# Gate products of the second pass made unit by unit, both halves of the channels from one row half, instead of in pairs on two row halves

## The chip, the cores and the metric

One NeuronCore of a Trainium2 chip runs the whole kernel. The metric is device microseconds of one execution; the kernel before takes 1087.93 us, the median of 3 runs (1086.52 to 1091.54).

## The reference, cut to what matters

One layer of a graph network over 6250 tokens of 256 channels. After a layer norm (`xn`) two branches are added to `x`, then a mixture of experts.

```python
# mix branch (linear attention with a gate)
out  = q @ (softmax(k over tokens)^T v)          # per head of 32 channels
gate = sigmoid(gelu(xn @ Wg1 + bg1) @ Wg2 + bg2) # 256 -> 64 -> 256
mix  = (out * gate) @ Wproj + bproj
x = x + gnn(xn, src, dst) + mix                  # gnn: gathered rows, softmax over 4 heads
x = x + experts(layernorm(x))                    # 8 experts, top 2, 256 -> 1024 -> 256
```

The change concerns the second product of the gate, `gelu(...) @ Wg2`, whose contraction has only 64 rows.

## The kernel before

Tokens are cut into 49 tiles of 128. Pass 1 turns x, makes the projections and the 64 gate channels of each tile (tile HGT: seven tiles of a group side by side, the first four on the upper 64 partitions and the last three on the lower 64), the keys, and the context of the attention. The context is folded into one matrix m1. **Pass 2** then runs over 14 units: each group of seven tiles gives a unit of four tiles (512 columns, even number u) and one of three (384 columns, odd u). The last stage sends each token to its two experts through the DRAM table `slots`, in 105 expert tiles.

The program of each engine is written out by hand, and semaphores join them; within an engine the order of the code is the order of execution. For a unit u of pass 2:

- TensorE `gate(g, f)` (L1327, both units of group g for channel half f; banks 0 and 1), `mixed(u)` (m1 times the turned x, banks 2 and 3, L1194), `proj(u)` (the projection of the unit's og tile, banks 4 to 7, L1194), each one unit later.
- ScalarE `gates(g, f)` (the tanh that makes a sigmoid, L623), `spreads` (squares for the second layer norm, L629), `norms` (the normalised rows, L640).
- VectorE `gated(u)` (og = (tanh + 1) x mixed, L951), `new_rows` (x plus projection, L960), `scales2` (L966 to L969), and between them the gnn branch for a batch of five tiles: `head_logits` (L841 to L847), which waits for gathered rows, `head_mix` (L855 to L865), `add_rows` (L879). In units 6 and 7 it also chooses the experts of the first 11 tiles, up to a scan (L1024); TensorE then counts the positions (L1377 to L1381).
- GpSimd gathers the rows (L457, L460), raises the variances to the power -1/2 (L410) and scatters finished rows into `slots` (L472). The scatters wait for those powers of later and later units.
- SyncE loads the second-layer weights of the experts (L276), stores each finished unit (L311), and, between the stores of units 12 and 13, loads the rows of the first two expert tiles (L292 to L294) and the first-layer weights of the second (L285).

A gate bank is free when its tanh has been taken (semaphore `b_sg`), a tanh buffer when its og product is made (`b_og`), and banks 2 and 3 likewise (`b_og`). `gate_no(u, f)` turns unit and half into the count at which a gate is done; the counts follow the order (0,0), (1,0), (0,1), (1,1) of (unit, half) in a group. The tanh of odd units goes to the space of two weights no longer needed (`wk_sb`, `wqT_sb`), so that both units of a group have buffers of their own.

Of the kernel before, what the change touches and what calls it, by code (L numbers as in the profile page):

```python
# [5 lines left out]
P = 128  # L6
# [4 lines left out]
NK = C // P  # L11
GT = 7
# [3 lines left out]
GH = C // 4  # L16
# [24 lines left out]
def gps_layer(nc, x, edges, wk, wqT, wv, wgnn, attn, wproj, bproj, vecs, wg1, bg1, wg2,  # L41
# [3 lines left out]
    ACT = mybir.ActivationFunctionType  # L45
# [3 lines left out]
    with ExitStack() as ctx:  # L49
# [16 lines left out]
        HGT = sb("HGT", [P, NG, 4 * P])  # L66
# [17 lines left out]
        og = kall[:, 0:2048].rearrange("p (u f n) -> p u f n", u=2, f=NK)  # L84
        sg = kall[:, 2048:3072].rearrange("p (f n) -> p f n", f=NK)
# [22 lines left out]
        wk_sb = sb("wk_sb", [P, NK, C])  # L108
        c2T = wk_sb
        wqT_sb = sb("wqT_sb", [P, NK, C])  # L110

        sgs = [[sg[:, f, :] for f in range(NK)], [w[:, :, :].rearrange("p k c -> p (k c)") for w in (wk_sb, wqT_sb)]]
        wpx = sb("wpx", [P, NK, C + LX])
        wg2_sb = sb("wg2_sb", [P, C])
        ident, onesC = sb("ident", [P, P]), sb("onesC", [P, P])
# [12 lines left out]
        vec = sb("vec", [P, 3, NK])  # L128
# [39 lines left out]
        half = sb("half", [P, 1])  # L168
        bank = [ctx.enter_context(nc.psum_tensor(f"bank{b}", [P, 512], fp32)) for b in range(8)]

        def sems(prefix, names):
# [21 lines left out]
        b_gate, b_out, b_sg, b_og, b_proj, b_x2, b_var, b_va, b_va2, b_rs, b_rr, b_nb, b_lg, b_xf = sems(  # L193
            "b", "gate out sg og proj x2 var va va2 rs rr nb lg xf")
# [18 lines left out]
        UNITS = [(t, min(t + 4, (g + 1) * GT)) for g in range(NG) for t in (g * GT, g * GT + 4)]  # L213
# [25 lines left out]

        def stored(b, j):  # L240
            return 16 * len([v for v in range(NU) if UNITS[v][0] < b and v % 2 == j])

        def gate_no(u, f):
            return 4 * (u // 2) + 2 * f + u % 2 + 1

        def pairs(engine, a, b, step):
            with engine.Fori(a // 2, b // 2) as i:
# [271 lines left out]
        def _(act):  # L519
# [92 lines left out]
            act.wait_ge(c_m1, 1)  # L612
            nc.scalar.copy(m1[:, 0, :], bank[7][:, 0:C]).then_inc(c_m1c, 1)


            def gates(g, f):
                for j in range(2):
                    u = 2 * g + j
                    n = (UNITS[u][1] - UNITS[u][0]) * P
                    act.wait_ge(b_gate, gate_no(u, f))  # L620
                    if g >= 1:
                        act.wait_ge(b_og, 2 * (u - 2) + f + 1)
                    nc.scalar.activation(sgs[j][f][:, 0:n], bank[j][:, 0:n], ACT.Tanh, bias=vec[:, 2, f:f + 1], scale=0.5).then_inc(b_sg, 1)  # L623

            def spreads(t):
                act.wait_ge(b_x2, t + 1)
# [33 lines left out]
            def expert(t):  # L660
                return act.value_load(te[0:1, ds(t, 1)], min_val=0, max_val=NE - 1)

            gates(0, 0)
            for u in range(NU + 2):
                if u < NU and u % 2 == 0:
                    gates(u // 2, 1)
                if u < NU - 1 and u % 2 == 1:
                    gates(u // 2 + 1, 0)
                if u in B_ALPHA:
                    alphas(B_ALPHA[u])  # L670
                if 1 <= u <= NU:
                    a, b = UNITS[u - 1]
                    for t in range(a, b):
                        spreads(t)
                if u == NU + 1:
                    act.wait_ge(l_f, 3 * 16)
                    act.wait_ge(s_list, 1)
                    rows(0, 0, expert(0))
                    rows(1, 1, expert(1))
                for v in range(SCALED[u - 1] if u else 0, SCALED[u]):  # L680
                    norms(v)
                if u in COUNTED:
                    odds(COUNTED[u])
# [45 lines left out]
        def _(dve):  # L729
# [213 lines left out]
            def gated(u):  # L943
                a, b = UNITS[u]
                n = (b - a) * P
                for f in range(NK):
                    dve.wait_ge(b_out, 2 * u + f + 1)
                    dve.wait_ge(b_sg, gate_no(u, f))
                    if u >= 2:
                        dve.wait_ge(b_proj, UNITS[u - 2][1])  # L950
                    nc.vector.scalar_tensor_tensor(out=og[:, u % 2, f, 0:n], in0=sgs[u % 2][f][:, 0:n], scalar=1.0, in1=bank[2 + f][:, 0:n],  # L951
                                                   op0=ALU.add, op1=ALU.mult).then_inc(b_og, 1)

            def new_rows(t):
# [226 lines left out]
        def _(pe):  # L1181
# [134 lines left out]
                                          start=(t == 0), stop=(t == NT - 1))  # L1316
                mm.then_inc(k_ctx, 1)


            def gate(g, f):  # L1320
                for j in range(2):
                    u = 2 * g + j
                    n = (UNITS[u][1] - UNITS[u][0]) * P
                    rows = slice(j * GH, (j + 1) * GH)
                    if g or f:
                        pe.wait_ge(b_sg, gate_no(u, f - 1) if f else gate_no(u - 2, 1))
                    nc.tensor.matmul(bank[j][:, 0:n], wg2_sb[rows, f * P:(f + 1) * P], HGT[rows, g, 0:n],  # L1327
                                     start=True, stop=True).then_inc(b_gate, 1)

            def mixed(u):  # L1330
# [14 lines left out]
                        pe.wait_ge(b_x2, t - 3)  # L1345
                    summed(bank[4 + t % 4][:, 0:C + LX], lambda f: og[:, u % 2, f, (t - a) * P:(t - a + 1) * P], lambda f: wpx[:, f, :], b_proj)

            gate(0, 0)
            pe.wait_ge(c_c2, NK)
            for k in range(NK):  # L1350
                for f in range(NK):
# [32 lines left out]
                mm.then_inc(s_pos, 1)  # L1384

            for u in range(NU + 1):
                if u < NU and u % 2 == 0:
                    gate(u // 2, 1)
                if u < NU:
                    mixed(u)  # L1390
                if u < NU - 1 and u % 2 == 1:
                    gate(u // 2 + 1, 0)
                if u >= 1:
                    proj(u - 1)
                if u in COUNTED:
                    pe.wait_ge(b_og, 2 * u + 1)
                    counted(COUNTED[u])
# [107 lines left out]
```

## Time and profile before

| | |
|---|---|
| median of 3 runs | 1087.93 us |
| profiled execution | 1090.21 us, its span 1088.4 us |
| TensorE busy | 1042.6 us (96%), mean granted clock 0.977 |
| ScalarE, VectorE, GpSimd busy | 46%, 36%, 42% |
| gate products, 512 columns (L1327) | 28 records, 17.6 us busy |
| gate products, 384 columns (L1327) | 28 records, 14.9 us busy |

The span runs from the first to the last instruction; the time of an execution has a little around it. A matmul in fp32 stands in the trace as two records, one for each of two passes, so 28 matmuls of L1327 give 56 records; in time order neighbours are merged, and a merged row names the shape of the first. "PEld" is the loading of weights into TensorE. In brackets stands how long the engine was idle before the row, and for whom.

### The profile page before, as it was taken

How to read it: one execution, taken by the hardware profiler on the slowest of the kernel's cores; microseconds unless marked ns; L12 is line 12 of the kernel's file. 1: busy time of each engine (PE TensorE's matmuls, PEld its weight loads, DVE VectorE, ACT ScalarE, POOL GpSimd, SP SyncE). 2: the span in 40 equal slices, each digit the busy share in tenths (PEclk: the TensorE clock that was granted, in tenths of full speed). 3: DMA queues.
4: the chain of work that ended last, by engine and by line, in shares of the span. 5: the costliest groups of instructions: out<-in, count | busy, mean ns of one | idle time of the engine just before them, and what ended most of it. 6: DMA issues, size and time to landing. Idle time of an engine off the chain costs nothing.

```text
span 1088.4 us, 25575 instructions
## 1 busy us (share of the span) xinstructions
PE 1042.6 (96%) x6224; PEld 908.1 (83%) x6225; DVE 395.8 (36%) x1370; ACT 503.9 (46%) x1418; POOL 452.7 (42%) x377
## 2 busy tenths in 40 slices
PE   7999989888997999999999999999999999999996
PEld 5667868454556999999999999999999999999995
DVE  4562586567664553222222222222222222222221
ACT  2666541225676454444444444444444444444441
POOL 2644768785561776666224222221222222112222
PEclk9999999789898999999999999999999999999998
DMA  9233112344376988888777766666766666776662
GB/s 291 89 111 101 47 50 56 121 150 148 137 250 200 259 248 239 246 245 247 193 193 205 206 179 181 188 190 193 192 187 185 180 182 186 192 193 191 187 180 32
DMA packets 145415, 191.85 MB, mean 176 GB/s; under 512 B 92160, under 2 KB 125312, under 8 KB 130784
## 3 DMA queue, kind: packets, MB, share of 16 engines
q1 hardware_dynamic: 104880, 155.68, 46.3%
q0 software_dynamic: 24128, 35.42, 14.3%
q10 hardware_dynamic: 16368, 0.30, 1.2%
q8 instruction: 16, 0.26, 0.1%
q14 instruction: 23, 0.19, 0.1%
HBM read 149.25 MB, written 42.09 MB: 176 GB/s over the span
## 4 chain that ended last, share of the span: by engine, by line
PE 77%; POOL 10%; issue 4%; DVE 4%; DMA 3%; ACT 1%; SPq 1%; POOLq 0%; ACTq 0%; DVEq 0%
PE bank L1406 34%; PE bank L1417 33%; PE bank L1194 8%; POOL RING L457 4%; POOL RING L460 3%; POOL slots L472 2%; POOL KX L410 1%; PE bank L1189 1%; DMA RING<-al_table,edges_i 1%; DMA al_table<-KX 1%; DMA slots<-X,KX 1%; DVE RING L861 1%; SPq L294 0%; DMA X<-x_in 0%; DVE X L879 0%
## 5 line engine op out<-in xcount | busy, mean ns | idle before, releaser
L1417 PE MATMUL bank<-KX,HGT 128*128 x1680 | 379.9, 379 | 2.6 <-ACT HGT L690 2.6
L499 POOL DMA_INDIRECT rows_out<-RING,GM x105 | 163.4, 1556 | 481.1 <-DMA rows_out<-RING,GM 421.0
L690 ACT ACTIVATE HGT<-bank,GM 128x128 f32<-128x128 f32 x840 | 228.6, 383 | 284.9 <-PE bank L1406 284.8
L1417 PEld LDWEIGHTS bank<-KX,HGT 128*128 128x128 f32 x1680 | 311.3, 190 | 40.8 <-issue 2.8
L1141 DVE TENSOR_TENSOR RING<-bank,KX 128x256 f32<-128x256 f32 x105 | 44.6, 425 | 535.1 <-PE bank L1417 522.6
L1406 PEld LDWEIGHTS bank<-RING,GM 128*128 128x128 f32 x1696 | 199.6, 194 | 10.0 <-issue 7.4
L1406 PE MATMUL bank<-RING,GM 128*128 128x128 f32 x1696 | 200.1, 277 | 7.0 <-issue 7.0
L1406 PEld LDWEIGHTS bank<-RING,X 128*128 128x128 f32 x1664 | 193.8, 192 | 2.9 <-issue 0.4
L1406 PE MATMUL bank<-RING,X 128*128 128x128 f32 x1664 | 194.3, 275 | 0.2 <-DMA X<-w_in 0.2
L656 ACT ACTIVATE RING<-RING,GM 128x128 f32<-128x128 f32 x210 | 105.4, 604 | 104.0 <-issue 102.3
L472 POOL DMA_INDIRECT slots<-X,KX x98 | 96.8, 987 | 32.4 <-issue 23.9
L1194 PE MATMUL bank<-wa,KX 128*128 128x373 f32 x196 | 68.9, 491 | 0.0
L457 POOL DMA_INDIRECT RING<-xt_table,edges_i x49 | 55.7, 1136 | 23.0 <-issue 13.6
L460 POOL DMA_INDIRECT RING<-al_table,edges_i x49 | 56.2, 1147 | 14.9 <-issue 14.9
L1194 PE MATMUL bank<-KX 128*128 128x512 f32 (+2 forms) x116 | 52.1, 598 | 1.9 <-DVE KX L951 1.9
L1194 PEld LDWEIGHTS bank<-wa,KX 128*128 128x128 f32 x196 | 36.2, 196 | 18.1 <-issue 1.7
L1107 DVE STREAM_TRANSPOSE RING<-RING 128x256 f32<-128x256 f32 x105 | 46.0, 438 | 13.1 <-DMA RING<-slots 13.1
L1194 PEld LDWEIGHTS bank<-KX 128*128 128x128 f32 x116 | 23.8, 215 | 29.0 <-issue 19.2
L1194 PEld LDWEIGHTS bank<-wpx,KX 128*128 128x128 f32 x196 | 36.7, 190 | 13.5 <-issue 7.1
L1194 PE MATMUL bank<-wpx,KX 128*128 128x265 f32 x196 | 46.6, 389 | 0.0
L1315 PE MATMUL bank<-X,KX 128*128 128x258 f32 x196 | 44.6, 391 | 1.5 <-ACT KX L606 1.5
L1315 PEld LDWEIGHTS bank<-X,KX 128*128 128x128 f32 x196 | 38.2, 195 | 7.8 <-issue 1.7
(241 smaller groups left out, 805.2 us busy)
## 6 DMA issues: line engine op xcount, KB each, us to landing
GM<-w_in SPq DMA_DIRECT2D x53, 1024.0 KB
X<-w_in SPq DMA_DIRECT2D x52, 1024.0 KB
RING<-slots SPq DMA_DIRECT2D x420, 32.0 KB
KX<-w_in SPq DMA_DIRECT2D x8, 1024.0 KB, 5.4
xt_table<-KX SPq DMA_DIRECT2D x7, 1036.0 KB, 4.7
X<-x_in SPq DMA_DIRECT2D x6, 896.0 KB, 11.1
rows_out<-X SPq DMA_DIRECT2D x7, 512.0 KB, 3.1
rows_out<-X SPq DMA_DIRECT2D x7, 384.0 KB, 3.2
```

The lines of the kernel that those rows point to most:

```text
L457: nc.gpsimd.indirect_dma_start(out=ring[:, s, 0:ROW], out_offset=None, in_=xt_table, in_offset=bass.IndirectOffsetOnAxis(ap=edges_i[:, 2 * ...
L460: nc.gpsimd.indirect_dma_start(out=ring[:, s, ROW:TAB], out_offset=None, in_=al_table, in_offset=bass.IndirectOffsetOnAxis(ap=edges_i[:, 2 ...
L472: nc.gpsimd.indirect_dma_start(out=slots[:, :], out_offset=bass.IndirectOffsetOnAxis(ap=slot_i[:, t, k:k + 1], axis=0), in_=x4[:, t, :], i ...
L499: nc.gpsimd.indirect_dma_start(out=out, out_offset=bass.IndirectOffsetOnAxis(ap=idx[:, u:u + 1], axis=0), in_=yw[:, u, :], in_offset=None, ...
L656: last = nc.scalar.activation(dst, src, ACT.Identity, scale=flng_sb[:, ds(e + k * NE, 1)], bias=flnb_sb[:, ds(e + k * NE, 1)])
L690: last = nc.scalar.activation(hidT[:, u, c * P:(c + 1) * P], bank[4 + 2 * u + c // HC][:, ds(c % HC * P, P)], ACT.Gelu, bias=b1_sb[:, ds(e ...
L1107: nc.vector.transpose(xq[:, u, :], xr[:, u, :]).then_inc(f_x, 1)
L1141: nc.vector.tensor_tensor(y1, bank[1 + u][:, 0:C], b2_all[:, ds(e * C, C)], ALU.add).then_inc(f_y1, 1)
L1194: mm = nc.tensor.matmul(out, lhs(k), rhs(k), start=(k == 0), stop=(k == NK - 1))
L1315: mm = nc.tensor.matmul(bank[4 + f][:, 0:2 + C], kall[:, t * C + f * P:t * C + (f + 1) * P], xe[:, t, 0:2 + C], start=(t == 0), stop=(t == ...
L1406: mm = nc.tensor.matmul(bank[4 + 2 * u + c // HC][:, c % HC * P:(c % HC + 1) * P], w1_tile[u][:, k * HID + c * P:k * HID + (c + 1) * P], x ...
L1417: mm = nc.tensor.matmul(bank[1 + u][:, 0:C], hidT[:, u, c * P:(c + 1) * P], w2_all[:, ds(e * (2 * HC * C) + c * C, C)], start=(c == 0), st ...
```

## The change

`gate(u)` makes both channel halves f of one unit, into banks 0 and 1. The two products use the same 64 rows of the array. The gate of unit 0 stands whole before the context chain, that of any later unit right before its `mixed(u)`. The tanh follows the same order, into one buffer for each f, which is free when the product of the unit before is made; the extra buffers and `gate_no` go. All engines count in the order (u, f).

```diff
-            def gates(g, f):
-                for j in range(2):
-                    u = 2 * g + j
-                    n = (UNITS[u][1] - UNITS[u][0]) * P
-                    act.wait_ge(b_gate, gate_no(u, f))
-                    if g >= 1:
-                        act.wait_ge(b_og, 2 * (u - 2) + f + 1)
-                    nc.scalar.activation(sgs[j][f][:, 0:n], bank[j][:, 0:n], ACT.Tanh, bias=vec[:, 2, f:f + 1], scale=0.5).then_inc(b_sg, 1)
+            def gates(u):
+                a, b = UNITS[u]
+                n = (b - a) * P
+                for f in range(NK):
+                    act.wait_ge(b_gate, 2 * u + f + 1)
+                    if u >= 1:
+                        act.wait_ge(b_og, 2 * (u - 1) + f + 1)
+                    nc.scalar.activation(sg[:, f, 0:n], bank[f][:, 0:n], ACT.Tanh, bias=vec[:, 2, f:f + 1], scale=0.5).then_inc(b_sg, 1)
...
-            gates(0, 0)
             for u in range(NU + 2):
-                if u < NU and u % 2 == 0:
-                    gates(u // 2, 1)
-                if u < NU - 1 and u % 2 == 1:
-                    gates(u // 2 + 1, 0)
+                if u < NU:
+                    gates(u)
...
-                    dve.wait_ge(b_sg, gate_no(u, f))
+                    dve.wait_ge(b_sg, 2 * u + f + 1)
...
-            def gate(g, f):
-                for j in range(2):
-                    u = 2 * g + j
-                    n = (UNITS[u][1] - UNITS[u][0]) * P
-                    rows = slice(j * GH, (j + 1) * GH)
-                    if g or f:
-                        pe.wait_ge(b_sg, gate_no(u, f - 1) if f else gate_no(u - 2, 1))
-                    nc.tensor.matmul(bank[j][:, 0:n], wg2_sb[rows, f * P:(f + 1) * P], HGT[rows, g, 0:n],
+            def gate(u):
+                a, b = UNITS[u]
+                g, half, n = a // GT, a % GT // 4, (b - a) * P
+                rows = slice(half * GH, (half + 1) * GH)
+                for f in range(NK):
+                    if u >= 1:
+                        pe.wait_ge(b_sg, 2 * (u - 1) + f + 1)
+                    nc.tensor.matmul(bank[f][:, 0:n], wg2_sb[rows, f * P:(f + 1) * P], HGT[rows, g, 0:n],
                                      start=True, stop=True).then_inc(b_gate, 1)
...
-            gate(0, 0)
+            gate(0)
...
             for u in range(NU + 1):
-                if u < NU and u % 2 == 0:
-                    gate(u // 2, 1)
+                if u >= 1 and u < NU:
+                    gate(u)
                 if u < NU:
                     mixed(u)
-                if u < NU - 1 and u % 2 == 1:
-                    gate(u // 2 + 1, 0)
                 if u >= 1:
                     proj(u - 1)
```

The places where instructions move are shown below as they stand in the program.

TensorE before, from the start of pass 2 to unit 2 (bank<-KX are mixed products, bank<-wpx,KX projections, bank<-HGT,wg_sb gate products; 128x512 belongs to a four-tile unit, 128x384 to a three-tile unit):

```order
L1365 MATMUL bank<-KX,wqT_sb 128x128 x4
L1327 MATMUL bank<-HGT,wg_sb 128x512
L1327 MATMUL bank<-HGT,wg_sb 128x384
L1194 MATMUL bank<-KX 128x512 x4
L1194 MATMUL bank<-KX 128x384 x4
L1327 MATMUL bank<-HGT,wg_sb 128x512
L1327 MATMUL bank<-HGT,wg_sb 128x384
L1194 MATMUL bank<-wpx,KX 128x265 x8
L1327 MATMUL bank<-HGT,wg_sb 128x512
L1327 MATMUL bank<-HGT,wg_sb 128x384
L1194 MATMUL bank<-KX 128x512 x4
L1194 MATMUL bank<-wpx,KX 128x265 x6
```

The same stretch of TensorE after the change:

```order
L1355 MATMUL bank<-KX,wqT_sb 128x128 x4
L1185 MATMUL bank<-KX 128x512 x4
L1317 MATMUL bank<-HGT,wg_sb 128x384 x2
L1185 MATMUL bank<-KX 128x384 x4
L1185 MATMUL bank<-wpx,KX 128x265 x8
L1317 MATMUL bank<-HGT,wg_sb 128x512 x2
L1185 MATMUL bank<-KX 128x512 x4
L1185 MATMUL bank<-wpx,KX 128x265 x6
```

No gate product stands between the context chain and unit 0's mixed products any more, and each later unit has a block of two products of its own size ahead of its mixed products, where before a block held one product of each unit of the group.

ScalarE before, in the rounds of units 3 and 4, which first take the tanh of units 4 and 5 for the first channel half and then that for the second (with the semaphores that an instruction waits for; KX is the tanh buffer of even units, wk_sb and wqT_sb those of odd ones):

```order
L623 ACTIVATE KX<-bank0,vec 128x512 [waits b_og,b_gate]
L623 ACTIVATE wk_sb<-bank1,vec 128x384 [waits b_og,b_gate]
L596 ACTIVATE HGS<-HGS 128x20 [waits g_sub]
L629 ACTIVATE KX,mv<-X 128x256 [waits b_var,b_x2] x4
L623 ACTIVATE KX<-bank0,vec 128x512 [waits b_og,b_gate]
L623 ACTIVATE wqT_sb<-bank1,vec 128x384 [waits b_og,b_gate]
L629 ACTIVATE KX,mv<-X 128x256 [waits b_var,b_x2] x3
L640 ACTIVATE X<-X,mv,KX 128x2x4x32 [waits b_outd0,b_nb]
```

The same place of ScalarE after:

```order
L617 ACTIVATE KX<-bank0,vec 128x384 [waits b_og,b_gate]
L617 ACTIVATE KX<-bank1,vec 128x384 [waits b_og,b_gate]
L591 ACTIVATE HGS<-HGS 128x20 [waits g_sub]
L623 ACTIVATE KX,mv<-X 128x256 [waits b_var,b_x2] x4
L617 ACTIVATE KX<-bank0,vec 128x512 [waits b_og,b_gate]
L617 ACTIVATE KX<-bank1,vec 128x512 [waits b_og,b_gate]
L623 ACTIVATE KX,mv<-X 128x256 [waits b_var,b_x2] x3
L634 ACTIVATE X<-X,mv,KX 128x2x4x32 [waits b_outd0,b_nb]
```

The number and the places of the tanh in ScalarE's queue are the same; which unit each serves has changed. The second pair of before belongs to units 4 and 5, that of after to unit 4 alone.

## Rows read from the trace of the kernel before

**Rows 1.** pass 2 and the experts by stage: PE, PEld, DVE, ACT, POOL, clock, DMA, GB/s.
```profile
188.90:324.50 135.60, 120.69 (x391) 70.95 (x390) 89.04 (x277) 66.53 (x170) 92.75 (x93) 0.89 0.49 161
...
343.90:1088.40 744.50, 733.69 (x4996) 689.66 (x4996) 192.37 (x731) 335.06 (x1044) 245.75 (x189) 0.99 0.71 196
```

**Rows 2.** TensorE in order of time, 200 to 250 us (start, us, engine, line, what).
```profile
200.76 2.04 PE L1327 MATMUL bank<-HGT,wg_sb 64*128 64x512 f32 x4 [1.14 <-ACT KX L623]
...
210.54 1.12 PE L1327 MATMUL bank<-HGT,wg_sb 64*128 64x512 f32 x4
211.59 3.85 PE L1194 MATMUL bank<-wpx,KX 128*128 128x265 f32 x16
215.37 1.12 PE L1327 MATMUL bank<-HGT,wg_sb 64*128 64x512 f32 x4
216.43 3.70 PE L1194 MATMUL bank<-KX 128*128 128x512 f32 x8
219.96 2.85 PE L1194 MATMUL bank<-wpx,KX 128*128 128x265 f32 x12
...
234.15 1.65 PE L1327 MATMUL bank<-HGT,wg_sb 64*128 64x384 f32 x2 [2.87 <-ACT wk_sb L623]
235.72 5.87 PE L1194 MATMUL bank<-KX 128*128 128x512 f32 x8
```

**Rows 3.** granted TensorE clock (PEclk) in three short stretches.
```profile
233.00:234.00 1.00, 0.00 (x0) 0.65 0.41 133
281.00:282.00 1.00, 1.00 (x4) 0.96 0.30 108
334.00:336.00 2.00, 2.00 (x12) 0.57 0.96 352
```

**Rows 4.** VectorE in order of time, at its two waits for a gather.
```profile
232.11 0.18 DVE L841 TENSOR_TENSOR HGS<-RING 128x20 f32<-128x20 f32 x1 [5.93 <-DMA RING<-al_table,edges_i]
...
232.86 0.55 DVE L951 SCALAR_TENSOR_TENSOR KX<-wk_sb,bank 128x384 f32<-128x384 f32 x1
...
259.49 0.17 DVE L841 TENSOR_TENSOR HGS<-RING 128x16 f32<-128x16 f32 x1 [2.25 <-DMA RING<-al_table,edges_i]
```

**Rows 5.** TensorE in order of time, 246 to 345 us.
```profile
260.98 2.85 PE L1194 MATMUL bank<-KX 128*128 128x384 f32 x8 [1.92 <-DVE KX L951]
...
273.31 0.70 PE L1377 MATMUL bank<-KX 128*128 128x88 f32 x2 [4.66 <-DVE KX L1024]
...
274.67 2.07 PE L1327 MATMUL bank<-HGT,wg_sb 64*128 64x512 f32 x4
276.68 5.87 PE L1194 MATMUL bank<-KX 128*128 128x512 f32 x8
...
307.39 1.91 PE L1327 MATMUL bank<-HGT,wg_sb 64*128 64x512 f32 x4
```

**Rows 6.** GpSimd in order of time, where the scatters begin to run through.
```profile
286.96 2.52 POOL L410 TENSOR_TENSOR KX<-KX,half 128x6 f32<-128x6 f32 x1 [2.00 <-DVE KX L969]
```

**Rows 7.** the chain that ended last, at the last of those scatters.
```profile
316.56 6.57 DMA slots<-X,KX
```

**Rows 8.** all engines and SyncE's queue in order of time, 318 to 350 us.
```profile
322.35 0.39 SPq L311 DMA_DIRECT2D rows_out<-X  x1
...
324.14 6.58 SPq L294 DMA_DIRECT2D RING<-slots  x8
...
331.48 5.82 PE L1406 MATMUL bank<-RING,GM 128*128 128x128 f32 x32 [7.00 <-issue]
331.49 0.36 SPq L285 DMA_DIRECT2D X<-w_in  x1
...
338.41 1.88 ACT L640 ACTIVATE X<-X,mv,KX 128x256 f32<-128x256 f32 x3 [4.53 <-issue]
...
343.95 3.72 PE L1417 MATMUL bank<-KX,HGT 128*128 x16 [2.64 <-ACT HGT L690]
```

**Rows 9.** SyncE's waits between 190 and 345 us (total, times, longest).
```profile
SPq L292 <- DMA slots<-X,KX: 0.4, 1, 0.4
```

More of the change, by code:

```diff
@@ L110, in gps_layer @@
         wqT_sb = sb("wqT_sb", [P, NK, C])
-        sgs = [[sg[:, f, :] for f in range(NK)], [w[:, :, :].rearrange("p k c -> p (k c)") for w in (wk_sb, wqT_sb)]]
         wpx = sb("wpx", [P, NK, C + LX])
@@ L241, in stored @@
             return 16 * len([v for v in range(NU) if UNITS[v][0] < b and v % 2 == j])
-        def gate_no(u, f):
-            return 4 * (u // 2) + 2 * f + u % 2 + 1
         def pairs(engine, a, b, step):
@@ L947, in gated @@
                     dve.wait_ge(b_out, 2 * u + f + 1)
-                    dve.wait_ge(b_sg, gate_no(u, f))
+                    dve.wait_ge(b_sg, 2 * u + f + 1)
                     if u >= 2:
                         dve.wait_ge(b_proj, UNITS[u - 2][1])
-                    nc.vector.scalar_tensor_tensor(out=og[:, u % 2, f, 0:n], in0=sgs[u % 2][f][:, 0:n], scalar=1.0, in1=bank[2 + f][:, 0:n],
+                    nc.vector.scalar_tensor_tensor(out=og[:, u % 2, f, 0:n], in0=sg[:, f, 0:n], scalar=1.0, in1=bank[2 + f][:, 0:n],
                                                    op0=ALU.add, op1=ALU.mult).then_inc(b_og, 1)
```

## The prediction

> **What bounds the kernel now.** I read the stages first, then TensorE's order of time through the second pass, then the waits of the engines that feed it. Pass 2 lies between 188.9 and 324.5 us. TensorE is busy for 120.69 of its 135.6 us, so most of it is TensorE's, with some 15 us of holes [rows 1]. The 744.5 us from 343.9 on (the experts) are TensorE's almost without a hole (733.69 busy). The change can move only when the experts start.
>
> A group of seven tiles costs TensorE, start to start, 3.53 us for the mixed products of a four-tile unit (216.43 to 219.96), 2.69 for the projections of a three-tile unit (219.96 to 222.65), 3.78 for those of a four-tile unit (211.59 to 215.37), by its columns 2.65 for the mixed products of a three-tile unit, and 1.05 for each pair of gate products (210.54 to 211.59) [rows 2]. The holes are three. Before 234.15 a gate pair waits 2.87 us for ScalarE's tanh [rows 2]; that tanh had waited for VectorE, which stood 5.93 us for the rows that the gather fetches and made the og tile (the gated sum) only at 232.86 [rows 4]. Before 260.98 unit 7's mixed product waits 1.92 us for VectorE, again after a gather (2.25 us at 259.49) [rows 4, 5]. Before 273.31 the routing count waits 4.66 us for VectorE's scan [rows 5]. The first and the third hole also drop the granted clock from 2.4 to 1.2 GHz [rows 3]: the mixed products after them take 5.87 us instead of 3.70 [rows 2, 5].
>
> How pass 2 hands over: GpSimd scatters the first tiles without a pause from 286.96, released by unit 7's statistics (VectorE L969), and the last scatter, issued at 316.56, lands at 323.13 [rows 6, 7]. SyncE, in program order, stores unit 12 (322.35), waits for the scatter (only 0.4 us), issues eight loads from 324.14, then expert weights at 331.49, and the store of unit 13 stands right behind them [rows 8, 9]. ScalarE's last normalisation waits for that store (338.41); the gelu and the first second-layer product (343.95) follow [rows 8].
>
> **The change, part by part.** *Count of instructions.* 28 gate matmuls (56 records), 28 tanh and 28 og products before and after; shapes of tanh and og products are the same. ScalarE and VectorE do the same work. What moves is pairing and place.
>
> *Gate blocks.* A full-speed pass of 512 columns takes 0.43 us (3.53 us for eight), one of 384 about 0.32 [rows 2]. A pair of before has two passes of each, 1.49 us if queued, and takes 1.05: the two row halves run side by side, 0.86 for the longer and 0.19 of bubble. After, both products of a unit use the same half, so I count them in a row: 4 x 0.43 + 0.19 = 1.91 us for a four-tile unit, 4 x 0.32 + 0.19 = 1.48 for a three-tile unit. A group goes from 2.10 to 3.39, +1.29 us; over seven groups +9.0. Bounds: without bubble 1.72 and 1.28; with the bubble at each product 2.10 and 1.68.
>
> The Trainium skill bears on this ("TensorE: Matmul & The Clock Gate", Part 3: Packing small matmuls): products in distinct row groups run concurrently, with about 4 ns more for a second tile, and a small-K product alone takes as long as a full one. By that rule a pair would be 0.86 us, where the row says 1.05, and a group would lose 1.28 us, the same difference within 0.01.
>
> *Up to unit 4.* Unit 0's two products stand before the context chain, where there was idle time; at 200.76 a cold pair of 2.04 us and a 1.14 us wait leave the path [rows 2]. With the clock coming back at about the same time, that is a lead of some 1.3 us. Between there and unit 4's mixed product, gates of units 1 to 4 (6.78) replace five pairs (5.25): +1.5. Without its stall (2.87) and the cold excess of its pair (0.5), before would have started unit 4's mixed product at 232.3 instead of 235.72 [rows 2]; after arrives at 232.5. The gates no longer wait for the late tanh; the mixed product itself now waits for unit 3's og tile, ready at 232.86 + 0.55 = 233.4 [rows 4], at most 1.2 us sooner if the gathers follow VectorE's earlier start. So the wait is at most 0.9 us. A stall of 1.92 us left the clock alone, one of 2.87 did not [rows 2, 3, 5], so the clock should stay, and TensorE is 4.5 to 5 us ahead when unit 4's mixed products end.
>
> *Units 5 to 7.* The lead is paid back: +2.8 us for gates 5 to 7 (4.87 against two pairs, 2.10), about 0.3 at unit 5 for VectorE, and about 1.2 and 0.7 us at gates 6 and 7, which wait for a tanh that stands in ScalarE's queue behind the normalisations (0.63 us a tile, up to seven tiles [rows 8]). TensorE then reaches unit 7's mixed product at about 259, as before its 1.92 us of waiting, and meets the gather of the last batch: VectorE's wait ends at 259.49 [rows 4] whatever TensorE did; GpSimd issues the gathers one after the other. Unit 7's mixed product starts at 259.9 to 260.9 instead of 260.98; I take a lead of 0.5 us, since the gathers start after VectorE's head mix, which gains a little.
>
> *The count.* The chain from there to the scan (273.31) is VectorE's, so TensorE is there 0.5 us sooner too, after a longer idle time; the clock will be low again. Now unit 8's gates follow: cold, 4 x 0.86 + 0.3 = 3.7 us instead of 2.0 (274.67 to 276.68) [rows 5]. Before, the clock rose at 281.0, 7.7 us after work began [rows 3]. After 273.31 - 0.5 and 1.36 of counting the gates end at 277.85, the mixed products run 2.65 us at the low level until 280.5, and end at 282.7 against 282.4. So unit 7's statistics, and with them the scatters, move by +0.3. After the hole that ends at 331.48 the clock was up again between 334 and 336, some 4.2 us after work began by the mean of that stretch [rows 3, 8]; with that here it would be -1.4; with the upper gate cost +0.9.
>
> *Units 9 to 13.* No hole is left to hide in; before, only the last pair shows a delay (1.91 us busy at 307.39 instead of 1.12 [rows 2, 5]). After: 3 x 1.48 + 2 x 1.91 = 8.26. Before: 4 x 1.05 + 0.8 = 5.0. So +3.3 (2.3 to 4.3 by the bounds). The end of pass 2 on TensorE comes 3.6 us later, at 328.
>
> *What that costs.* Expert work of tile 0 may start 3.6 us later without harm: TensorE has 2.6 us idle before 343.95 and also waits for weights [rows 8]. But SyncE's store of unit 12 waits for unit 12's rows, also 3.6 us later (322.35 to 325.9), and has only 0.4 us of slack against the scatter [rows 8, 9]; eight loads, the weights, the store of unit 13, the last normalisation and the gelu all follow in a row. So the experts start 3.6 - 0.4 = 3.2 us later. **The sum: 0.3 + 3.3 - 0.4 = +3.2 us**; bounds -1.4 + 2.3 - 0.4 = +0.5 and 0.9 + 4.3 - 0.4 = +4.8.
>
> The profiled execution took 1090.21 us (span 1088.4 and 1.8 around it); with the sum it would be 1093.4. It is 2.3 above the median of 1087.93 that I forecast against: 1091.1.
>
> **Rivals.**
> *A: the holes absorb nothing.* If each stall stays as long as it is, because VectorE's chain and the gathers are pushed back with TensorE, the whole +9.0 shows, less 0.4: 1096.5. For it: ScalarE's tanh behind normalisations can hold gates 6 and 7, and every og tile of a unit must be used before its tanh buffer is free, half a group sooner than before. Against: both stalls end at gathers that GpSimd paces. It decides if the gather's landing moves with TensorE by more than 2 us. Chance 0.12. This is the rival on the other side of the bound (slower by over 0.5%, 5.4 us).
> *B: an early clock.* The count's cold stretch is half as long and unit 7 comes 1.4 us sooner; 1089.4. Before had the longest of its cold stretches there. Chance 0.15.
> *C: products on one half do not pipeline.* Each gate block costs 2.10 or 1.68. Units 9 to 13 add 1.0 us, unit 8 0.4: 1092.5. For it: the bubble of 0.19 may be two exposed weight loads. Chance 0.10.
> *D: the gates cost nothing more*, products on one half overlapping as on two: units 9 to 13 save 0.4 us, unit 8 1.7, and SyncE then waits for the scatter, which comes 1.7 sooner: about 1086. Against: passes of full-height products queue, 0.43 us each [rows 2]. Chance 0.03.
> *E: a real gain.* If the count's wait shrank too (VectorE's scan 5 us sooner because nothing holds VectorE in units 3 to 6), scatters and experts would start 5 us or more sooner: 1082. Against: VectorE's chain starts at the landing of the last gather. Chance 0.04.
>
> **How the numbers follow.** The central case has 0.56. The range 1087 to 1095 covers it with its bounds, B and C, and leaves out A, D and E (0.19). A difference of 0.5% (5.4 us) is about what a measurement of this kernel can tell from no change. Same: central, B, C, D and a small part of A, 0.82. Slower by more: most of A and the central case's tail, 0.14. Faster by more: E, 0.04.
>
> **What the profile after would show.** Gate blocks of 1.9 and 1.5 us on TensorE; no ScalarE wait before 234 and no low clock there; unit 4's mixed products at about 233 in 3.7 us; a wait on VectorE before unit 7's mixed products; the count at about 273 after 5 us or more of idle time, and low clock until about 280; the last projections ending near 328; SyncE's store of unit 12 near 326 with no wait for the scatter behind it; the first second-layer product near 347. Wrong would be: gate blocks near 1.05, a stall of over 2.3 us before unit 4, a scatter that lands after 326, or a start of the experts that has moved without SyncE's store.

## The result and the profile after

| | before | after |
|---|---|---|
| median | 1089.7 us (7 runs, 1086.52 to 1091.78) | 1094.8 us (7 runs, 1092.24 to 1095.95) |
| profiled execution, its span | 1090.21, 1088.4 us | 1095.29, 1093.4 us |
| TensorE busy | 1042.6 us | 1050.9 us |
| gate line (L1327, after L1317), records and busy time | 56, 20.0 us | 56, 26.5 us |

The ratio is 1.0049, with an interval of 1.0037 to 1.0061: slower by 5.3 us (4.0 to 6.6). The forecast was +3.2 on a median of 1087.93, so 1091.1. The time lies in the range given (1087 to 1095), near its upper end; part of that is the median of before, which is 1.8 us higher over seven runs than over the three that the forecast went by. The loss is real and larger than forecast: its interval leaves out no change, and reaches past the bound of 0.5% beyond which only 0.14 had been given. (The forecast took 0.5% for about the least that a measurement can tell from no change; seven runs of each kernel tell 0.12%.) (In before the two products of a pair run at the same time. The 17.6 and 14.9 us given per shape ahead of the forecast count that time twice; counted once the line is busy for 20.0 us. What a gate block costs is read from how far apart its start and that of the next row are.)

The stages after, to be read against [rows 1] (columns as there):

```profile
188.40:327.30 138.90, 127.95 (x391) 75.56 (x390) 89.39 (x277) 66.66 (x170) 92.19 (x93) 0.90 0.48 158
...
347.40:1093.40 746.00, 735.14 (x4996) 690.88 (x4996) 192.22 (x732) 335.00 (x1044) 244.84 (x189) 0.99 0.71 195
```

Pass 2 is 3.3 us longer for TensorE, with 7.3 us more busy time. The stage that the change doesn't touch is longer too, 746.0 us against 744.5. TensorE in order of time through pass 2 after (start, us, engine, line, what; L1317 is the gate, L1185 mixed products and projections, L1367 the count):

```profile
206.09 1.55 PE L1317 MATMUL bank<-HGT,wg_sb 64*128 64x384 f32 x4
207.58 2.85 PE L1185 MATMUL bank<-KX 128*128 128x384 f32 x8
...
230.01 1.98 PE L1317 MATMUL bank<-HGT,wg_sb 64*128 64x512 f32 x4
231.92 3.70 PE L1185 MATMUL bank<-KX 128*128 128x512 f32 x8
...
254.31 1.55 PE L1317 MATMUL bank<-HGT,wg_sb 64*128 64x384 f32 x4
258.62 4.18 PE L1185 MATMUL bank<-KX 128*128 128x384 f32 x8 [2.76 <-DVE KX L942]
...
270.96 0.70 PE L1367 MATMUL bank<-KX 128*128 128x88 f32 x2 [4.22 <-DVE KX L1015]
...
272.31 3.78 PE L1317 MATMUL bank<-HGT,wg_sb 64*128 64x512 f32 x4
276.02 5.89 PE L1185 MATMUL bank<-KX 128*128 128x512 f32 x8
281.75 2.85 PE L1185 MATMUL bank<-wpx,KX 128*128 128x265 f32 x12
...
320.83 6.43 PE L1185 MATMUL bank<-wpx,KX 128*128 128x265 f32 x28
```

A gate block takes 1.91 us start to start for a four-tile unit (230.01 to 231.92) and 1.49 for a three-tile unit (206.09 to 207.58). The stall before unit 4 [rows 2] is gone in this execution, and its mixed products run at full speed. Unit 7's mixed products wait 2.76 us for VectorE instead of 1.92 [rows 5], and this time the clock falls: 4.18 us instead of 2.85. Unit 7's gather, which had landed at 259.49 [rows 4], is there 2.36 us sooner, and the count 2.35 us sooner. VectorE after, at the gather ahead of unit 4 and at that one:

```profile
226.48 0.18 DVE L832 TENSOR_TENSOR HGS<-RING 128x20 f32<-128x20 f32 x1 [1.07 <-DMA RING<-al_table,edges_i]
...
257.13 0.18 DVE L832 TENSOR_TENSOR HGS<-RING 128x16 f32<-128x16 f32 x1 [4.74 <-DMA RING<-al_table,edges_i]
```

The part behind pass 2, TensorE, ScalarE and SyncE's queue after, to be read against [rows 8]:

```profile
325.14 0.40 SPq L306 DMA_DIRECT2D rows_out<-X  x1
...
326.35 6.59 SPq L289 DMA_DIRECT2D RING<-slots  x8
...
333.17 0.99 ACT L650 ACTIVATE RING<-RING,GM 128x128 f32<-128x128 f32 x2 [0.37 <-issue]
...
334.17 0.40 SPq L306 DMA_DIRECT2D rows_out<-X  x1
...
334.27 5.82 PE L1394 MATMUL bank<-RING,GM 128*128 128x128 f32 x32 [7.00 <-issue]
...
336.29 6.50 SPq L289 DMA_DIRECT2D RING<-slots  x8
...
341.86 1.88 ACT L634 ACTIVATE X<-X,mv,KX 128x256 f32<-128x256 f32 x3 [5.70 <-issue]
...
346.06 0.45 DVE L1098 STREAM_TRANSPOSE RING<-RING 128x256 f32<-128x256 f32 x1 [10.81 <-DMA RING<-slots]
...
347.40 5.40 PE L1405 MATMUL bank<-KX,HGT 128*128 x16 [3.74 <-ACT HGT L681]
...
351.16 0.39 DVE L1015 TENSOR_TENSOR_SCAN KX<-HGS,KX 128x112 f32<-128x112 f32 x1
...
352.64 0.37 PE L1367 MATMUL bank<-KX 128*128 128x112 f32 x2
```

And rows of before at the same places that the forecast had not looked at: the loads of the next expert tiles, the transpose that needs them, VectorE's next scan, and the count behind the first second-layer product.

```profile
333.90 6.50 SPq L294 DMA_DIRECT2D RING<-slots  x8
...
342.11 0.45 DVE L1107 STREAM_TRANSPOSE RING<-RING 128x256 f32<-128x256 f32 x1 [9.14 <-DMA RING<-slots]
...
347.19 0.39 DVE L1024 TENSOR_TENSOR_SCAN KX<-HGS,KX 128x112 f32<-128x112 f32 x1
347.64 0.47 PE L1377 MATMUL bank<-KX 128*128 128x112 f32 x2
```

The last projections are 2.79 us later (318.04 to 320.83), the store of unit 12 as well (322.35 to 325.14), everything that SyncE issues behind it 2.21 (324.14 to 326.35). Then the delay grows. The store of unit 13 takes 7.69 us from issue to the normalisation that waits for it, instead of 6.46; so this is at +3.45, and so is the product (343.95 to 347.40). The loads issued at +2.39 are transposed at +3.95: from issue to use 9.77 us instead of 8.21. And the product itself takes 5.24 us to the next row instead of 3.69. The count is 5.0 us later. The granted clock of after shows why:

```profile
348.00:350.00 2.00, 2.00 (x8) 1.65 (x7) 1.79 (x7) 2.00 (x10) 0.00 (x0) 0.68 0.19 37
350.00:352.00 2.00, 2.00 (x6) 1.53 (x6) 1.41 (x6) 1.97 (x5) 0.00 (x0) 0.50 0.42 63
352.00:354.00 2.00, 2.00 (x17) 1.92 (x16) 0.08 (x1) 0.81 (x2) 0.00 (x0) 0.96 0.80 283
```

TensorE had been idle for 3.74 us instead of 2.64, and 1.2 GHz is granted through most of the product.

Why do the same transfers take longer? The last store (384 KB) with its time from issue to landing, before and after:

```profile
rows_out<-X SPq DMA_DIRECT2D x1, 384.0 KB, 6.4
...
rows_out<-X SPq DMA_DIRECT2D x1, 384.0 KB, 7.6
```

While it is under way in after, the profile has one transfer of 16 KB on a queue of its own, of the kind that it calls "instruction", from 339.04 to 340.00 us. Before, the like of it ran from 333.02 to 333.98, ahead of the first packet of the store (336.08). The store has sixteen landings. Fifteen of them are in by 340.26 us (before 337.96: +2.30, about the delay of its issue), the sixteenth only at 341.77 (before 338.32). Of its 384 packets the last 24, a sixteenth, start at 339.98, when the 16 KB are through. The loads of the next expert tiles show the same: 60 of 64 landings are in by 343.89 us (before 341.57), the last four from 345.39 to 346.03 (before 341.59 to 342.08), and the transpose starts at 346.06. So one sixteenth of each transfer is late, and the late part stands behind a transfer of instructions.

### The profile page after: what moved, and what is told of

Its sections match the earlier page's. It is cut to its first block, busy times and chain, and to the rows that moved or that the text cites. A ratio compares the mean times of both kernels' runs of the same rounds, so it can differ in the third digit from the quotient of the medians.

```text
span 1093.4 us, 25576 instructions
## 1 busy us (share of the span) xinstructions
PE 1050.9 (96%) x6224; PEld 913.9 (84%) x6225; DVE 395.5 (36%) x1370; ACT 504.0 (46%) x1418; POOL 451.7 (41%) x377
## 4 chain that ended last, share of the span: by engine, by line
PE 85%; POOL 6%; DVE 3%; issue 3%; DMA 2%; ACT 1%; POOLq 0%; SPq 0%; ACTq 0%; DVEq 0%
PE bank L1394 35%; PE bank L1405 33%; PE bank L1185 13%; POOL RING L452 3%; POOL RING L455 2%; PE bank L1317 2%; PE bank L1180 1%; DMA RING<-al_table,edges_i 1%; DMA al_table<-KX 1%; POOL KX L405 1%; DVE RING L852 0%; DVE X L870 0%; DMA X<-x_in 0%; DMA rows_out<-RING,GM 0%; DVE KX L901 0%
## 5 line engine op out<-in xcount | busy, mean ns | idle before, releaser
L1185 PE MATMUL bank<-wa,KX 128*128 128x373 f32 x196 | 68.7, 491 | 0.0
L452 POOL DMA_INDIRECT RING<-xt_table,edges_i x49 | 53.6, 1095 | 21.6 <-issue 13.6
L455 POOL DMA_INDIRECT RING<-al_table,edges_i x49 | 56.0, 1142 | 14.9 <-issue 14.9
L1185 PE MATMUL bank<-KX 128*128 128x512 f32 (+2 forms) x116 | 53.3, 608 | 3.3 <-DVE KX L942 2.8
L1185 PEld LDWEIGHTS bank<-wa,KX 128*128 128x128 f32 x196 | 36.2, 196 | 18.1 <-issue 1.7
L1185 PEld LDWEIGHTS bank<-KX 128*128 128x128 f32 x116 | 23.4, 215 | 31.8 <-issue 22.4
L1185 PEld LDWEIGHTS bank<-wpx,KX 128*128 128x128 f32 x196 | 37.6, 192 | 11.0 <-issue 3.5
L1185 PE MATMUL bank<-wpx,KX 128*128 128x265 f32 x196 | 46.4, 388 | 0.0
```

The lines of the kernel that those rows point to most:

```text
L452: nc.gpsimd.indirect_dma_start(out=ring[:, s, 0:ROW], out_offset=None, in_=xt_table, in_offset=bass.IndirectOffsetOnAxis(ap=edges_i[:, 2 * ...
L455: nc.gpsimd.indirect_dma_start(out=ring[:, s, ROW:TAB], out_offset=None, in_=al_table, in_offset=bass.IndirectOffsetOnAxis(ap=edges_i[:, 2 ...
L1185: mm = nc.tensor.matmul(out, lhs(k), rhs(k), start=(k == 0), stop=(k == NK - 1))
```

## The experiments

The theory after the first look: (1) more gate time in units 1 to 7 costs nothing, since the gathers pace that part; (2) in units 8 to 13 it goes through to the last projection; (3) from there it reaches the experts by way of SyncE's order and the landing of the last store; (4) a low clock in the first second-layer product adds to it. The rivals: TensorE time counts everywhere (A of the forecast), and the loss behind pass 2 has another cause than the clock or the store. Executions reach pass 2 up to some 3 us apart, so spans of one run are measured from one row of it to another, above all from the last projections to the first-layer product of the next expert tile ("the handover": 30.73 us before, 318.04 to 348.77; 32.85 after, 320.83 to 353.68).

**Gates of units 1 to 4 made twice** (same banks, same data; 6.0 us more).

```diff
                 for f in range(NK):
...
+                    if 1 <= u <= 4:
+                        nc.tensor.matmul(bank[f][:, 0:n], wg2_sb[rows, f * P:(f + 1) * P], HGT[rows, g, 0:n],
+                                         start=True, stop=True)
                     nc.tensor.matmul(bank[f][:, 0:n], wg2_sb[rows, f * P:(f + 1) * P], HGT[rows, g, 0:n],
                                      start=True, stop=True).then_inc(b_gate, 1)
```

> The kernel after, with both gate products of units 1 to 4 made twice (the copy writes the same values; nothing is left out). That is 2 x 1.71 + 2 x 1.28 = 6.0 us more TensorE work before the gather that TensorE waits for at unit 7 (wait of 2.76 us at 258.62, then low clock to 263). Theory (the holes before the routing count absorb early work): the wait at unit 7 and its low clock go, the count stays within 0.5 us of 270.96, the experts start within 1 us of the kernel after: ratio to before 1.004 to 1.006. Rival (late is late: TensorE's work passes on one to one, as in rival A): count 6.0 us later, ratio 1.0104.

Measured: 1.0045 (1.0028 to 1.0063), where after has 1.0049. Six microseconds of TensorE vanish. Its rows at unit 7, at the count and at the first second-layer product:

```profile
260.09 2.85 PE L1185 MATMUL bank<-KX 128*128 128x384 f32 x8
...
269.76 0.43 PE L1370 MATMUL bank<-KX 128*128 128x88 f32 x2 [3.25 <-DVE KX L1015]
...
344.95 3.72 PE L1408 MATMUL bank<-KX,HGT 128*128 x16 [3.62 <-ACT HGT L681]
349.16 0.47 PE L1370 MATMUL bank<-KX 128*128 128x112 f32 x2 [0.49 <-DVE KX L1015]
```

TensorE now reaches unit 7 just in time, with no wait and no low clock. The last gather (255.77 us) stands 60.00 us behind the last products of the context chain (195.77); in after it was 60.09 (257.13 and 197.04). It doesn't move with TensorE: rival A is out. The last two rows say more: here the product runs at full speed after 3.62 us of idle time, but the count then waits 0.49 us for VectorE's scan. So VectorE stands close behind TensorE at this place.

**Gates of units 10 to 13 made twice** (again 6.0 us; `if u >= 10`).

> The kernel after, with both gate products of units 10 to 13 made twice: again 6.0 us of TensorE work, 4.7 of it before the rows of unit 12. Theory (SyncE's store of unit 12 stands ahead of the expert loads and waits for TensorE; no hole is left): store of unit 12 and all behind it 4.7 us later than in the kernel after, ratio 1.0092, give or take 0.0015 for the clock at the first second-layer product. Rival (GpSimd's chain of scatters sets the start of the experts and TensorE has slack): ratio 1.005.

Measured: 1.0084 (1.0066 to 1.0103), 9.1 us above before and 3.8 above after. From unit 9's gates to the last projections this kernel takes 42.32 us, after 36.31: all of the 6.0 arrives there. The product is again slow after its wait:

```profile
349.64 5.40 PE L1408 MATMUL bank<-KX,HGT 128*128 x16 [3.72 <-ACT HGT L681]
```

The pair of experiments settles (1) and (2): the same work costs nothing ahead of the count and shows behind it. By the times it shows with 3.8 of the 6.0 us; the count of this execution comes after 5.67 us of waiting, and the intervals of the two ratios reach 1.3 and 2 us to either side, so I don't read more into the difference.

**The idle time filled** (seven products of 256 columns whose result nobody reads, ahead of the first second-layer product).

```diff
             hidden(1, 0, 1)
+            for c in range(7):
+                nc.tensor.matmul(bank[3][:, 0:C], ident[:, :], wpx[:, 0, 0:C], start=True, stop=True)
             for e in range(NE):
                 pe.wait_ge(l_w2[e], 16)
```

> The kernel after, with seven extra matmuls of 256 columns (3.0 us, result unused) between the first layer of expert tile 1 and the first second-layer product, where TensorE is idle for 3.74 us. Theory (1.55 of the 5 us are low clock, because that idle time grew from 2.64 to 3.74 us): the idle time falls under 1 us, the clock stays up, the first second-layer product takes 3.7 us instead of 5.24, ratio 1.0035 instead of 1.0049. Rival (the slow product is slow for its operands or its load, not for the clock): 1.0049 or more.

Measured: 1.0048 (1.0033 to 1.0063). No gain by the time. The trace:

```profile
345.53 3.72 PE L1405 MATMUL bank<-KX,HGT 128*128 x16 [0.82 <-ACT HGT L681]
349.85 0.47 PE L1367 MATMUL bank<-KX 128*128 128x112 f32 x2 [0.61 <-DVE KX L1015]
```

The product has its full speed again, 1.68 us less. But the count now waits for the scan, and the handover takes 32.07 us, 0.78 less than after. So the low clock exists, but it is worth about a microsecond at most, because VectorE's scan is the next to arrive. That it was the filling that kept the clock up is likely and not shown: with the early gates twice the clock stayed up behind 3.62 us of idle time that nothing filled. Of theory (4) half is left; the times can't resolve it.

**The store of unit 13 moved ahead in SyncE's queue.** Only the loads of the first expert tile now stand before it; those of the second, and its weights, behind it.

```diff
                 if u == 13:
                     sp.wait_ge(s_scat[0], 32 * RANGES[0][1])
                     load(0, 0, 0)
-                    load(1, 1, 0)
-                    fetch_w1(1, 1)
                 if u == NU:
+                    load(1, 1, 0)
+                    fetch_w1(1, 1)
```

> The kernel after, with SyncE's order changed at one place: the store of unit 13 stands behind the loads of expert tile 0, ahead of the loads of tile 1 and the weights of tile 1. Theory (ScalarE's last normalisation, and so the first gelu, waits for that store in SyncE's queue): store at about 330 instead of 334.17, normalisation at about 334 instead of 341.86, first second-layer product at about 344.2, right behind the first layer of tile 1, at full clock: 4.7 us less, ratio 1.0005. Rival (the first gelu waits for something else, or the weights that are now 0.5 us later hold TensorE): ratio 1.0049.

Measured: 1.0031 (1.0015 to 1.0047), 2 us less than after by the two ratios, where 4.7 had been expected; the two intervals overlap, so the times alone don't show the gain. The trace does, and it shows where the rest went:

```profile
333.61 6.70 SPq L289 DMA_DIRECT2D RING<-slots  x8
...
341.19 0.45 DVE L1098 STREAM_TRANSPOSE RING<-RING 128x256 f32<-128x256 f32 x1 [7.79 <-DMA RING<-slots]
...
341.44 3.71 PE L1405 MATMUL bank<-KX,HGT 128*128 x16
...
346.92 0.47 PE L1367 MATMUL bank<-KX 128*128 128x112 f32 x2 [1.76 <-DVE KX L1015]
```

The first second-layer product has no wait at all, and the handover takes 29.74 us, 3.1 less than after. The loads are used 7.58 us after their issue, not 9.77. What is left is 1.76 us for VectorE's scan. So the store's landing was on the path, and VectorE is the next wait. (The store's data now go out before the instruction transfer, which starts at 332.74 us; its last landing is 0.1 us behind the others.)

**The same move in the kernel before** (same diff).

> The kernel before, with the store of unit 13 moved ahead of the loads of tile 1 as in the run store_after. Theory (what bound the first gelu was SyncE's queue, in the kernel before too, and what is won is given back in part to VectorE's scan for the next count, which held TensorE 1.76 us in store_after): 1 to 2.5 us less, ratio 0.998. Rival (it helped only because the kernel after comes later): ratio 1.000.

Measured: 0.9991 (0.9979 to 1.0003), not to be told from no change; the time leaves the theory and its rival standing. The handover takes 29.71 us instead of 30.73, and the count again waits 1.93 us for the scan. With the store out of the way both kernels have the same handover, 29.7 us. So after's longer one (2.1 us) hangs on that store and the loads around it.

**Unit by unit, but on both row halves.** The one part of the change that costs is that both products of a unit use the same 64 rows. Here every unit has tiles on both halves (two on the first half of the rows, two or one on the second), a product on each half runs beside the other, and each half has a bank of its own for both f. One tanh reads both banks (for a three-tile unit that includes 128 unused columns).

```diff
-                at = j * P if j < 4 else (j - 4) * P + GH
+                at = (0, P, GH, P + GH, 2 * P, 3 * P, 2 * P + GH)[j]
...
                 for f in range(NK):
-                    nc.tensor.matmul(bank[f][:, 0:n], wg2_sb[rows, f * P:(f + 1) * P], HGT[rows, g, 0:n],
-                                     start=True, stop=True).then_inc(b_gate, 1)
+                    for half in range(2):
+                        rows, m = slice(half * GH, (half + 1) * GH), n - 2 * P if half else 2 * P
+                        nc.tensor.matmul(bank[half][:, f * 2 * P:f * 2 * P + m], wg2_sb[rows, f * P:(f + 1) * P],
+                                         HGT[rows, g, at:at + m], start=True, stop=True).then_inc(b_gate, 1)
```

> Unit by unit as in the kernel after, but the tiles of a unit are laid on both row halves (first two on the upper, the rest on the lower 64 rows), so that each channel half is made by two products of at most 256 columns side by side. Same results. Theory (the cost of the change is the missing overlap of the two row halves, 1.29 us a group, from unit 8 on): gate blocks of 1.05 to 1.2 us, TensorE's pass 2 after the count 4 to 5 us shorter than in the kernel after, the experts start with the kernel before or up to 1 us sooner: ratio 1.000 (0.998 to 1.002). Rival (it is the order unit by unit, with its tighter buffers, that costs): waits for ScalarE at the gates, ratio 1.003 or more.

Measured: 0.9991 (0.9978 to 1.0004). The loss is gone.

```profile
281.06 1.13 PE L1320 MATMUL gb<-HGT,wg_sb 64*128 64x256 f32 x8
282.12 2.85 PE L1187 MATMUL bank<-KX 128*128 128x384 f32 x8
...
304.63 1.13 PE L1320 MATMUL gb<-HGT,wg_sb 64*128 64x256 f32 x8 [1.29 <-ACT KX L619]
...
341.39 3.72 PE L1408 MATMUL gb<-KX,HGT 128*128 x16 [2.04 <-ACT HGT L683]
```

A unit's four products take 1.06 us, start to start, where after takes 1.91 and 1.49. Nothing is gained over before, though: unit 4 waits 5.95 us for VectorE, with a low clock behind it, and one block waits 1.29 us for a tanh. From the count to the last projections it takes 45.70 us (270.06 to 315.76), where before takes 44.73 and after 49.87. So in pass 2 it is the row half, not the order by units, that costs. The time says less than that: the handover is 30.31 us instead of 32.85, and in this program the instruction transfer comes only at 343.65 us, behind the landings that it delays in after. Some 2.5 of the 6 us between the two kernels thus arise in the handover, where that transfer and the clock differ, and not in the gates. The Trainium skill ("TensorEngine Tiling (Array Packing)", Restrictions and Gotchas, Gotcha 1) says that different row tiles write to different PSUM banks and can't use one at the same time; that is why a bank here belongs to a half and not to an f. No run here shows what sharing would cost.

**Both edits together.**

> Both edits, split and the moved store. Theory: they add up, 1 to 3 us under the kernel before, ratio 0.998 (0.9965 to 0.9995), with a wait for VectorE's scan before the second count. Rival (the scatters of GpSimd set the start once TensorE is early, and nothing more can be won): ratio as split alone.

Measured: 0.9983 (0.9969 to 0.9997), 1.8 us less than before (0.3 to 3.4), the only kernel whose interval leaves out no change on the fast side, and only just. That the two edits add up isn't shown: the split alone has 0.9991, well inside this interval, and the handover is no shorter (30.32 us, the split alone 30.31). The rival of this run stands. The product waits 0.18 us instead of 2.04, and VectorE's scan takes back what that gives:

```profile
340.66 3.72 PE L1408 MATMUL gb<-KX,HGT 128*128 x16 [0.18 <-ACT HGT L683]
346.21 0.48 PE L1370 MATMUL gb<-KX 128*128 128x112 f32 x2 [1.83 <-DVE KX L1017]
```

**Late gates twice, and the store moved.**

> The kernel after with gates of units 10 to 13 made twice (6.0 us more TensorE work) and the moved store. Theory (TensorE's late work passes on through unit 12's rows to SyncE and from there in a row): against store_after's 1.0031 it adds 4.7 us, ratio 1.0074. Rival (with the store out of the way late work is hidden): 1.0045 or less.

Measured: 1.0076 (1.0051 to 1.0100), against 1.0084 without the move; the interval is too wide to tell the two apart. In the trace the handover falls from 32.76 us (323.16 to 355.92) to 29.45 (326.09 to 355.54). The gates' extra time thus goes to the end with the landing of the last store off the path too: theory (2) doesn't need that landing. Nor is SyncE the only way. In the eight kernels other than the two split ones TensorE's first expert product starts 13.4 us after the last projections do (318.04 to 331.48 before, 320.83 to 334.27 after, 326.09 to 339.52 here). It follows ScalarE's work on the expert's rows (333.17 + 0.99 = 334.16 in after), and that stands in ScalarE's order behind the squares and the normalised rows of the last units. So late TensorE work comes back to TensorE by way of VectorE and ScalarE, with its full size; SyncE's way is the later one only while the last store stands behind the loads.

## Why the prediction was wrong in size

**Gate blocks: right.** 1.91 and 1.48 us were forecast, 1.91 and 1.49 came. Rivals C and D are out. The Trainium skill ("TensorE: Matmul & The Clock Gate", Part 3: Packing small matmuls) has products in distinct row groups run concurrently. The traces agree: the group lost 1.3 us when both products went to one half, and the split kernel, which puts the two halves side by side again, has them back; but a pair takes 1.05 us, not the 0.86 of one product.

**Up to unit 4: the number right, by slips that cancel.** There is no ScalarE wait and no low clock, and the mixed products start at 231.92 (232.5 to 233.4 had been said). But the forecast counts the pair at 200.76 twice, in the lead of 1.3 us and among the five pairs; four remain (4.20 us), so the gates add 2.6 and not 1.5. And the stall of before had cost more than 2.87 + 0.5: it also tore a pair apart, and without it the mixed products would have started at 231.20 (230.15 + 1.05). From there, -1.3 + 2.6 gives 232.5 again. The wait for unit 3's og tile didn't come because the gather landed at 226.48 instead of 232.11, 5.6 us sooner, where at most 1.2 had been allowed: its last issue was 2.7 us sooner (223.05 against 225.78) and took 3.4 us to land instead of 6.3. That isn't a property of the change. In the run late gates twice, the same program up to there, the gather took 6.75 us again, and the stall and the low clock were back:

```profile
229.68 6.26 PE L1185 MATMUL bank<-KX 128*128 128x512 f32 x8 [4.00 <-DVE KX L942]
```

It costs nothing there either: from the last products of the context chain to the count that run takes 73.92 us (194.29 to 268.21), and so does after (197.04 to 270.96).

**Units 5 to 7: missed.** I let gates 6 and 7 wait 1.2 and 0.7 us for their tanh; neither waits. And I took a lead of 0.5 us at the last gather; it is 2.36 us, of which some 0.5 was there before pass 2 began (the context chain's last products stand at 197.04 against 197.54). The gathers did follow VectorE's earlier start. The count follows the gather to 0.01 us: 13.82 us from one to the other before (259.49 to 273.31), 13.83 after (257.13 to 270.96). TensorE itself waited longer at unit 7 and lost 1.33 us there to a low clock, but under the cover of that same chain.

**The cold gates behind the count: the block right, the stretch mis-sized.** 3.7 us forecast, 3.71 measured from start to start, and the mixed products behind them take 5.89 us as before. But the forecast let the clock rise 7.7 us after work began again. It rose at about 280.5 (granted clock 0.50 in 279 to 280 us, 0.77 in the next), 9.5 us after 270.96. So unit 8 loses the whole 1.7 us of its longer gates and not 0.8: 10.79 us from the count to the projections (270.96 to 281.75) instead of 9.08. With the lead of 0.5 us that had been forecast and this stretch it would have been +1.2, above the upper bound of 0.9. The lead of 2.35 hides it, and the projections start 0.64 us earlier than before (281.75 against 282.39), not 0.3 later. Rival B, an early clock, did not come, nor did E.

**Units 9 to 13: right.** +3.3 forecast, +3.43 measured (281.75 to 320.83 is 39.08, before 35.65). So the last projections are at +2.79, not +3.6.

**SyncE's queue: right.** The wait for the scatter is gone (-0.58; -0.4 forecast), and the loads are issued at +2.21.

**The step that failed: "all follow in a row. So the experts start 3.6 - 0.4 = 3.2 us later."** It hands the delay on with its size unchanged and ends at the start of the experts. The start itself, 347.40 for "near 347", looks confirmed, but it is two misses that cancel: the queue was at +2.2, not +3.2, and the landing of the store added 1.23. Behind the start I had put nothing. There the loads of the next tiles, which take 1.56 us longer to be used, put VectorE's scan at +3.97 (347.19 to 351.16). That alone would hold the count until 351.55, about +3.9. And the hole ahead of the product, which I had called harmless because it was idle time, grew from 2.64 to 3.74 us; the clock fell, and the product ended 1.1 us behind the scan (352.64). That makes the +5.0. The sum as it should have been: -0.64 at unit 8, +3.43 for units 9 to 13, -0.58 at the scatter, +1.7 for the rows that VectorE waits for (0.2 of it in the queue, 1.56 in the transfers), and +1.1 of low clock: +5.0 us, against +5.0 in the span and 5.3 by the ratio. For neither of the last two had the forecast a term or a bound.

What is shown and what isn't: that late gate time reaches the experts is shown by the two kernels with late gates twice. That the store and the loads around it carry 2.1 us of the handover is shown by the traces of the kernels with the store moved; the times agree with it without resolving it. That the clock costs about 1 us is read from two traces (full speed, 32.07 and 31.91 us of handover against 32.85) and not confirmed by a time. That the transfers take 1.2 to 1.6 us longer because an instruction transfer falls among them is read from the traces and not tested by a run of its own, but they agree. In the three kernels built on after with the old order of SyncE it runs while the store is under way (from 336.58 us with the early gates twice, 341.28 with the late ones, 337.16 with the hole filled), the store's last landing is 1.4 to 1.6 us behind the other fifteen, and the loads take 9.84, 9.99 and 10.05 us from issue to use. In before and in the split kernel it doesn't, the last landing is 0.36 and 0.04 us behind, and the loads take 8.21 and 7.64. Why the transfer starts 4.8 us behind the first expert product in after and 1.5 in before stays open. It is then not the gates as such that cost these microseconds; another edit of the same programs could move them.

## What to carry to other kernels

A delay that is handed to a DMA queue need not come out with the same size: follow it past the first instruction that it reaches, to each engine that must arrive there (here ScalarE by the store, VectorE by the loads), look at what else uses the DMA engines in that stretch, the instruction transfers too, and price the next to arrive before counting on a cure. Idle time ahead of TensorE work isn't free slack: a hole that grows by a microsecond can cost another through the clock. And products that use half of the array should be laid out so that the two halves run side by side; half-height products in a row cost their full time wherever no other wait covers them.

## What the hardware showed that I had not expected

The length of an idle time does not by itself say whether the clock falls. In pass 2 a wait of 1.92 us left the next mixed products at 2.85 us, one of 2.76 made them 4.18. Ahead of the first second-layer product 2.64 us of idle time left it at 3.72, 3.62 us too (early gates twice), but 3.72 and 3.74 us made it 5.40 (late gates twice, and after). And in the kernel with both edits 2.10 us were enough:

```profile
231.69 5.40 PE L1187 MATMUL bank<-KX 128*128 128x512 f32 x8 [2.10 <-DVE KX L944]
```

So a forecast should carry both levels for holes between about 2 and 3.7 us.

A transfer is as late as its last sixteenth. One transfer of 16 KB of instructions, 0.96 us long, put the last landing of a 384 KB store 1.4 to 1.6 us behind the other fifteen in four kernels, and in after the last landings of the loads behind it 1.5 to 2.1 us behind the rest. In the summary of the DMA queues it is one packet among thousands.
